# Mask products ahead of the scores they add to, jobs in 32-row products behind the values, and value loads waited for a head at a time

## The edit

In a step with masks the mask products now come first and open the accumulation (`start=True, stop=False`); the scores add to them and close it. The wait for the second turn's buffer so stands ahead of all scores. Each turn is handed to ScalarE behind its own scores. The values follow at once, and the jobs come behind them. Window maxima, the turn of the maxima and the projection are written as four products of 32 output rows where one of up to 128 rows stood. Value loads wait at the first load of each head (four waits a quad), not at each of the thirteen.

```diff
+GROUP_STARTS = [i for i, load in enumerate(VALUE_LOADS) if i == 0 or VALUE_LOADS[i - 1][0] != load[0]]
...
         for i, (j, to, n, at, first, tiles) in enumerate(VALUE_LOADS):
-            if before is not None:
+            if before is not None and i in GROUP_STARTS:
                 queue.wait_ge(loaded, before + 16 * (len(PAIRS) + i))
...
         for j in range(4):
-            mm = self.nc.tensor.matmul(self.misc[:, j * WINDOW:(j + 1) * WINDOW],
-                                       queries[0:STACK, 4 * q + j, t * P:(t + 1) * P],
-                                       self.window_keys[0:STACK, 4 * q + j, :], start=True, stop=True)
+            for c in range(0, P, width):
+                mm = self.nc.tensor.matmul(self.misc[c:c + width, j * WINDOW:(j + 1) * WINDOW],
+                                           queries[0:STACK, 4 * q + j, t * P + c:t * P + c + width],
+                                           self.window_keys[0:STACK, 4 * q + j, :], start=True, stop=True)
...
                 for j in range(4):
+                    if j % 2 == 0:
+                        pe.wait_ge(exps_done, turns_before(n, s) + j // 2 + 1)
                     for c in range(BLOCKS):
                         tile, i = divmod(key_block(4 * q + j, kt, c), BLOCKS)
                         at, to = slice(i * BLOCK, (i + 1) * BLOCK), slice(c * BLOCK, (c + 1) * BLOCK)
-                        mm = nc.tensor.matmul(score_bank(turns_before(n, s) + j // 2, j % 2)[to, :], exclude_diag[at, at], masks[u][at, tile, :],
-                                              start=False, stop=True)
-                    if j % 2 == 1:
-                        mm.then_inc(scored, 1)
+                        nc.tensor.matmul(score_bank(turns_before(n, s) + j // 2, j % 2)[to, :], exclude_diag[at, at], masks[u][at, tile, :],
+                                         start=True, stop=False)
...
                     for c in range(CC):
-                        mm = nc.tensor.matmul(misc[:, j * DIM:(j + 1) * DIM], normedT[:, c, t * P:(t + 1) * P],
-                                              woT[:, c], start=c == 0, stop=c == CC - 1)
+                        for i in range(0, P, BLOCK):
+                            mm = nc.tensor.matmul(misc[i:i + BLOCK, j * DIM:(j + 1) * DIM],
+                                                  normedT[:, c, t * P + i:t * P + i + BLOCK],
+                                                  woT[:, c], start=c == 0, stop=c == CC - 1)
...
+                        if kt < ASSOC_TILES:
+                            exclude(u, n, s, kt)
                         for half in range(2):
                             turn = turns_before(n, s) + half
-                            pe.wait_ge(exps_done, turn + 1)
+                            if kt >= ASSOC_TILES:
+                                pe.wait_ge(exps_done, turn + 1)
...
-                                                          start=True, stop=kt >= ASSOC_TILES)
-                            if kt >= ASSOC_TILES:
-                                mm.then_inc(scored, 1)
-                        if kt < ASSOC_TILES:
-                            exclude(u, n, s, kt)
...
+                                                          start=kt >= ASSOC_TILES, stop=True)
+                            mm.then_inc(scored, 1)
+                        if s > 0:
+                            weigh_values(n, s - 1)
+                        pos, kind, arg = JOBS[n].get(s, (0, None, None))
+                        count = jobs_before(n) + pos
+                        if kind == "norm":
+                            fill_norm(count, n, arg)
+                        elif kind == "turn":
+                            fill_turn(count, arg)
                         if pair_at(n, s):
                             fill_pair(n, *pair_at(n, s))
-                        if s > 0:
-                            weigh_values(n, s - 1)
+                        if kind == "window":
...
+                            select.fill_window(pe, count, queries[1 - u], *arg, BLOCK)
+                        elif kind == "shift":
+                            pe.wait_ge(misc_drained, count)
+                            select.turn_maxima(misc_filled, BLOCK)
+                        elif kind == "proj":
+                            fill_proj(count, arg)
```

More of the change, by code:

```diff
@@ L263, in load_shift, with fill_window, turn_maxima @@
                              self.shift_parts[t * HEADS:(t + 1) * HEADS, j]).then_inc(loaded, 16)
-    def fill_window(self, pe, count, queries, t, q):
+    def fill_window(self, pe, count, queries, t, q, width=P):
         pe.wait_ge(self.misc_drained, count)
         for j in range(4):
-            mm = self.nc.tensor.matmul(self.misc[:, j * WINDOW:(j + 1) * WINDOW],
-                                       queries[0:STACK, 4 * q + j, t * P:(t + 1) * P],
-                                       self.window_keys[0:STACK, 4 * q + j, :], start=True, stop=True)
+            for c in range(0, P, width):
+                mm = self.nc.tensor.matmul(self.misc[c:c + width, j * WINDOW:(j + 1) * WINDOW],
+                                           queries[0:STACK, 4 * q + j, t * P + c:t * P + c + width],
+                                           self.window_keys[0:STACK, 4 * q + j, :], start=True, stop=True)
         mm.then_inc(self.misc_filled, 1)
-    def turn_maxima(self, signal):
-        self.nc.tensor.matmul(self.misc[0:TILES * HEADS, 0:P], self.maxima[:, :, :].rearrange("p t h -> p (t h)"),
-                              self.ident[:, :], start=True, stop=True).then_inc(signal, 1)
+    def turn_maxima(self, signal, width=TILES * HEADS):
+        flat = self.maxima[:, :, :].rearrange("p t h -> p (t h)")
+        for c in range(0, TILES * HEADS, width):
+            mm = self.nc.tensor.matmul(self.misc[c:c + width, 0:P], flat[:, c:c + width], self.ident[:, :],
+                                       start=True, stop=True)
+        mm.then_inc(signal, 1)
     def drain_window(self, dve, count, t, q):
@@ L1323, in _ @@
                         if pair_at(n, s):
                             fill_pair(n, *pair_at(n, s))
-                        if s > 0:
-                            weigh_values(n, s - 1)
+                        if kind == "window":
+                            if arg == (0, 0):
+                                pe.wait_ge(q_loaded[1 - u], 16 * len(PAIRS) * (m + u + 1))
+                                pe.wait_ge(window_loaded, 16 * len(PAIRS) * ((n + 1) // (CHUNKS // BATCH) + 1))
+                            select.fill_window(pe, count, queries[1 - u], *arg, BLOCK)
[4 more added lines that the diff above has]
+                            fill_proj(count, arg)
```

## The computation

```python
A = Sx - W                                        # 2048 - 128 = 1920
q_idx = x @ wqi.T + bqi
k_idx = x[:, :A] @ wki.T + bki
idx_scores = relu(einsum('bse,bae->bsa', q_idx, k_idx))
_, top_idx = top_k(idx_scores, 64)                # 64 of the 1920 keys for each token
k_g, v_g = gather(k_assoc, top_idx), gather(v_assoc, top_idx)
scores_assoc = einsum('bhsd,bhskd->bhsk', q, k_g) * scale
scores_work = einsum('bhsd,bhwd->bhsw', q, k_work) * scale      # the last 128 keys
weights = softmax(concatenate([scores_assoc, scores_work], -1))
out = weights[..., :64] @ v_g + weights[..., 64:] @ v_work
return out @ wo.T + bo
```

## Baseline

| | before |
|---|---|
| median of 3 runs | 3123.05 us (3109.57 to 3123.28) |
| profiled execution, its own time | 3113.61 us |
| its span | 3111.4 us |
| TensorE busy | 2971.6 us (96%) |
| VectorE busy | 2697.6 us (87%) |
| ScalarE busy | 2342.0 us (75%) |
| mean granted TensorE clock | 0.985 of full speed |

### One profiled run, no edit

The page is one execution under the profiler, slowest core; times in us unless marked ns, Lnnn a source line. Parts: engine busy times, 40 slices in busy tenths (PEclk is TensorE's granted clock), DMA queues, the critical chain, the costliest instruction groups (busy, mean ns, idle before and its releaser), DMA issues.

```text
span 3111.4 us, 94951 instructions
## 1 busy us (share of the span) xinstructions
PE 2971.6 (96%) x43386; PEld 1112.1 (36%) x43386; DVE 2697.6 (87%) x2541; ACT 2342.0 (75%) x2607; POOL 327.4 (11%) x453
## 2 busy tenths in 40 slices
PE   6889989999999998999999998999999998999998
PEld 3444433333333333333333332333333332333333
DVE  4499967999999999899999997999999998999600
ACT  3555547878787887788888876787878786787886
POOL 3333341000000111000001111000001110000000
PEclk9999999999999999999999999999999999999999
DMA  4667454121113342212022332102123422011100
GB/s 120 150 149 174 145 143 72 24 44 24 38 27 61 57 80 46 43 23 44 23 45 53 66 69 39 40 15 50 28 57 55 83 48 42 20 40 26 22 16 9
DMA packets 284918, 179.91 MB, mean 58 GB/s; under 512 B 179315, under 2 KB 274326, under 8 KB 284502
## 3 DMA queue, kind: packets, MB, share of 16 engines
q1 hardware_dynamic: 268246, 139.97, 20.5%
q0 software_dynamic: 14368, 33.38, 5.6%
q10 hardware_dynamic: 1888, 0.28, 0.1%
HBM read 86.26 MB, written 55.05 MB: 45 GB/s over the span
## 4 chain that ended last, share of the span: by engine, by line
PE 79%; ACT 3%; issue 2%; DVE 0%; DVEq 0%; ACTq 0%
PE outs L1253 30%; PE scores L1299 27%; PE scores L1210 11%; PE scores L1199 4%; ACT probs L1091 3%; PE misc L269 3%; PE misc L1234 2%; PE misc L1220 1%; PE misc L1226 1%; ACT heads_out L1064 0%; PE misc L275 0%; DVE normed L1108 0%; DVE heads_out L1116 0%; DVE y L1123 0%; DVE inverse L1106 0%
## 5 line engine op out<-in xcount | busy, mean ns | idle before, releaser
L1091 ACT ACTIVATE probs<-scores 128x1024 f32<-128x1024 f32 x2048 | 1980.0, 1022 | 518.0 <-PE scores L1210 493.6
L1299 PE MATMUL scores<-queries,keys 99*32 99x512 bf16 x16384 | 1086.8, 381 | 43.4 <-issue 43.3
L340 DVE MAX8 top<-index_scores 128x8 f32<-128x1920 f32 x512 | 1104.5, 2157 | 11.0 <-issue 0.7
L342 DVE MATCH_REPLACE8 index_scores<-top,index_scores 128x1920 f32<-128x1920 f32 x512 | 1097.1, 2143 | 0.0
L1253 PE MATMUL outs<-probs,v_sb 128*17 128x512 f32 x8192 | 1081.3, 600 | 12.0 <-ACT heads_out L1064 6.1
L1299 PEld LDWEIGHTS scores<-queries,keys 99*32 99x32 bf16 x16384 | 469.9, 96 | 898.8 <-issue 654.3
L1210 PE MATMUL scores<-masks,exclude_diag 32*32 32x512 bf16 x15360 | 418.8, 386 | 0.0
L1210 PEld LDWEIGHTS scores<-masks,exclude_diag 32*32 32x32 bf16 x15360 | 132.2, 88 | 411.6 <-issue 411.5
L1253 PEld LDWEIGHTS outs<-probs,v_sb 128*17 128x17 f32 x8192 | 137.2, 95 | 280.2 <-issue 145.1
L281 DVE TENSOR_REDUCE maxima<-misc 128x4 f32<-128x512 f32 x256 | 173.5, 678 | 37.8 <-PE misc L269 37.6
L1106 DVE RECIPROCAL inverse<-misc 128x16 f32<-128x16 f32 x64 | 15.9, 248 | 144.8 <-PE misc L1220 144.8
(11 more groups left out here) (104 smaller groups left out, 1346.7 us busy)
## 6 DMA issues: line engine op xcount, KB each, us to landing
queries<-q_parts SPq DMA_DIRECT2D x96, 256.0 KB, 4.2
keys<-k_parts POOLq DMA_DIRECT2D x84, 256.0 KB, 4.8
q_parts<-parts SPq DMA_DIRECT2D x32, 384.0 KB, 2.8
k_parts<-parts SPq DMA_DIRECT2D x32, 384.0 KB, 2.7
keys<-in_L_attn_x_dram SPq DMA_DIRECT2D x18, 512.0 KB, 3.6
values<-v_out SPq DMA_DIRECT2D x16, 544.0 KB, 5.3
residual<-res SPq DMA_DIRECT2D x16, 512.0 KB, 3.2
y<-residual SPq DMA_DIRECT2D x16, 512.0 KB, 4.5
```

Of the source, the lines that this page charges most:

```text
L340: self.nc.vector.max(self.top8[:, :], self.index_scores[p][:, :]).then_inc(self.topk_step, 1)
L342: self.nc.vector.match_replace(self.index_scores[p][:, :], self.top8[:, :], self.index_scores[p][:, :], -1.0)\
L1091: nc.scalar.activation(probs[s % 2][:, 2 * h:2 * h + 2], scores[:, buf * 2 * CHUNK:(buf + 1) * 2 * CHUNK] .rearrange("p (a s) -> p a s", a ...
L1299: mm = nc.tensor.matmul(score_bank(turn, j)[c * BLOCK:(c + 1) * BLOCK, :], keys[0:ROWS, head, at:at + BLOCK], queries[u][0:ROWS, head, :], ...
```

## Forecast, written ahead of the run

TensorE, busy for 96% of the span, was taken to bound the kernel. From 3123 us, 34 for value loads and 8 for window jobs came off, giving 3081; the prediction was 3078 us, range 3020 to 3118.

## Timing with the edit

The edit saved 2.5% of the run time.

The changed kernel takes 3040.6 us (median of 4 runs, 3040.16 to 3044.01) against 3117.28 us of the kernel before beside it: a ratio of 0.9752, with a 95% interval of 0.9732 to 0.9773. It is 77 us faster. The forecast was 3078 us, which is 39 us under 3117.28; its own sum was 42 us off the 3123 us that it started from.

A forecast was written before the change was run, and what follows sets the result against it.

The forecast's parts named there:

- The value loads: GpSimd's reload: four waits for thirteen end a four-quad reload over 50 us earlier; TensorE's 34.6 us of waits go nearly whole.
- moves work and removes none: New order of a step: masks' odd tile shape is still entered and left once, so no gain was counted.
- 2.22 us again: Plain step on TensorE (scores, masks, values, no job): expected to take the same 2.22 us as before.
- earlier hand-over: Scores reach ScalarE some 0.4 us earlier in the new order; said to help, with no gain given.
- 0.8 us earlier: The second turn's buffer is asked for 0.8 us earlier in a step; expected to be just free.
- The window job: Small products behind the values: first weights may load under them, 0.03 us off each of 256, about 8 us.
- The other side: Unhidden window-job weight loads and masks' earlier ScalarE wait cost 80 us, for 3170 us; slower by over 0.5%: chance 0.11.

## Looking back

### Why the prediction was right in its direction and too small

**The main cause.** The kernel gained 77 us, in two parts. The larger is the reload of keys and values at the three new sequences (chunks 4, 8 and 12), whose end TensorE had to wait for: with the value loads' waits thinned from thirteen to four for each group of four heads (quad) and nothing else changed, the kernel took 3072.5 us, 45 us less than before. The rest, 32 us, is the new order of the step with its jobs (the small products of another chunk, such as those for the window maxima) in 32 rows: 3072.5 to 3040.6 us. The forecast had 34 and 8 us for the two.

**The value loads: mechanism right, size too small.** The forecast took the end of three waits, 34.6 us of TensorE, by a reload that ends over 50 us earlier. The waits are gone as said; with the loads thinned alone the reload at the second sequence fell from 247 to 181 us, and in the changed kernel to 176. The term was mis-sized at 34 us and measured 45. The forecast left out that TensorE came out of these waits at a granted clock of 0.50 (1.2 GHz): scores took 1.83 us instead of 0.98 in the stretch of 4 to 6 us behind the waits of 9.0, 14.7 and 10.9 us. Step by step the traces show 41 us, of which 6 are plain steps behind the waits; the spans of the two profiled executions differ by 42 us (3111.4 to 3069.4). The 3 to 4 us left to the medians' 45 lie within the spread of the kernel before (3109.6 to 3123.3). By the Trainium skill ("TensorE: Matmul & The Clock Gate", Part 1: The HAM clock gate) a gate halves the array's clock when it was idle lately; the trace agrees, with 1.00 ahead of the wait and 0.50 behind it.

**The order of the step: the largest miss.** The forecast held that the new order "moves work and removes none" and put it at nothing. With the jobs left wide and VectorE's work cut in both, the new order alone took 3043.4 us against 3073.9 in the old: 31 us. For an ordinary step the forecast was nearly right ("2.22 us again"): the median plain step went from 2.21 to 2.20 us, which is 6 us over 488 of them. Such hundredths over all steps make some 10 us, an estimate. The rest lies mostly at the ends of quads (groups of four heads), whose last step has no masks. There the old order made TensorE wait for ScalarE, as scores were handed over only behind the masks: 14.6 us in all with the value loads thinned alone (600 to 2900 us), of which 7.7 ahead of index products and 6.9 ahead of values. In the changed kernel 0.8 us of it is left. The new order also has one change of product shape fewer there (the price of one is below). The forecast saw the earlier hand-over as a help and put no price on it. That the earlier wait for the second turn's buffer would cost nothing was right: ahead of masks TensorE waited 0.8 us in all, from 600 to 2900 us. Its "0.8 us earlier" was too much: the wait moved from the middle of the scores (0.49 us into the step) to the middle of the masks (0.18), which is an estimate of 0.3 us from the lengths of these groups.

**The window job: the wrong mechanism.** The forecast gave 0.03 us for each of 256, by weights that load under the values. TensorE gains 0.11 us a job (a step with a window job went from 2.54 to 2.43 us), and by the shape of the products instead. Products of 32 output rows (scores, values, narrow jobs), the masks' products of 32x32 weights, and products of 128 output rows (wide jobs) are three shapes, and each change from one to another costs about 0.11 us: the values last 0.86 us before a job of 32 rows and 0.97 before the masks or a wide job; the narrow window job lasts 0.23 us before scores, its own shape, and 0.33 before the masks, another. Before, a window step had three changes (to masks, to job, to values); now it has two. With the jobs wide again in the new place the window step took 2.53 us, and the kernel, with VectorE's work cut in both, 3043.4 us instead of 3009.2: shape is worth 34 us, and place alone saves a window job nothing that a plain step doesn't save too (0.01 us). What passes inside TensorE at a change no row shows. By the Trainium skill ("TensorEngine Tiling (Array Packing)", Key Properties) "Mode switching requires drain"; the trace agrees in that each change costs time, 0.11 us.

**Where half of it went.** Of what order and shape give TensorE, the time shows only half, and the forecast has no such limit. VectorE was busy for 87% of the span before, but for 244.4 of 250 us in a stretch from the middle of the run, and for 245.1 after. Once TensorE's steps got shorter, VectorE's drains came too late for the window jobs (19.1 us of waits from 600 to 2900 us), and the chain that ended last went from 79% TensorE to 50% VectorE. With the window maxima taken over a quarter of the keys, which leaves out part of the result (173 us of VectorE's work, then 74), the changed kernel took 3009.2 us, 31 us less; the old order, with the same relief, gained nothing (3073.9 against 3072.5 us). So order and shape are worth 65 us to TensorE and 32 us to the kernel.

**The masks' place.** With narrow jobs behind the values but the masks behind the scores, and VectorE relieved, the kernel took 3067.3 us, 58 us more than with masks in front. The jobs that stay wide (index scores, norm, turn) then pay a change of shape more each (0.12 us on 206), and ScalarE gets its scores later (23 us of waits). That is only 7 us less than the old order with the same relief (3073.9 us). So the parts of the change need each other: they do not add up one by one.

**The other side.** The feared costs, sixteen small weight loads of a window job that don't hide and an earlier wait of the masks for ScalarE, did not come: the narrow window job takes 0.33 us ahead of the masks, as the wide one did, and 0.23 where scores, of its own shape, follow.

### What to carry to other kernels

List the shapes of the matmuls along a step and count the changes between neighbours; put small jobs beside, and in the shape of, the work that surrounds them, and let wide ones share a change that the step makes anyway. A wait of TensorE can cost more than its length: behind waits of 9 to 15 us it worked for 4 to 6 us at the lower clock. Before pricing a gain on the busiest engine, look how near the second is in the steady stretch, and not over the whole span: here VectorE was at 87% of the span but at 98% of the steady stretch before the change, and it kept half of what order and shape gave TensorE.

### What the runs showed that was not expected

- The same thirteen loads a quad, with the same waits, took 257.0 us instead of 246.6 at the second sequence when the step around them was in the new order. So the reload's waits for TensorE grew from 34.6 to 61.7 us, and the new order was worth 14.6 us with them and 32 without. What slows the loads stays open.
- A change of shape between groups of products costs 0.11 us even where only the column count of the next weights differs: the values (128x17 weights) last 0.97 us ahead of 96x128 weights, and 0.86 ahead of 96x32 ones.
- Taking 100 us of work off VectorE changed nothing in the old order of TensorE's products (3072.5 and 3073.9 us) and brought 31 us in the new one (3040.6 to 3009.2), though VectorE was as full in the old (244 of 250 us).
